# An attention and expert layer: products with values in one piece per group of heads, and no negation of row maxima

## The chip, the cores and the metric

The kernel runs on one core of a Trainium2 chip. The metric is the device time of one execution in microseconds; the median of several executions is given.

## The reference

One transformer layer on x of 8 images (batch entries) by 512 rows by 128 channels. Attention has 16 heads of 8 channels, with relative positions: each score gets two more terms that depend on the clipped distance of query and key. After it comes a layer of 8 experts, two for each row, and a shared one.

```python
h = layernorm(x) * (1 + ca) + sa
scores = einsum('bhqd,bhkd->bhqk', Q, K) * scale
scores = scores + c2p + p2c          # gathered by clip(k - q + 64, 0, 127)
probs = softmax(scores, axis=-1)     # exp(s - max(s)) / sum
ctx = einsum('bhqk,bhkd->bhqd', probs, V)
x = x + ga * (ctx @ Wo.T + bo)
h = layernorm(x) * (1 + cb) + sb
x = x + gb * (shared_ffn(h) + sum over top-2 experts of w_e * ffn_e(h))
```

## The kernel before

The program is written by hand for each engine, with semaphores between them. The attention walks over 8 x 16 = 128 heads, in slots. Slot u does, in two halves, the work of head u and of its neighbours; here a head's place is u mod 16, its position within its image, and a group is four heads in a row (QG = 4, group g has heads 4g to 4g+3).

In each half of slot u TensorE computes the scores of two of head u's four tiles of 128 queries by 512 keys (`scores`, with the skewed position rows `winp` added by transposes, lines 486 and 489), transposes two tiles of probabilities of head u-1 (`turn_probs`, line 587), does what the place asks for (projections at place 2, the context's transposes at 4, end rows at 4, output product at 5, values at 8, ranks of the experts at 14, `h_cols` of the next image at 1), and makes raw position products for head u+4 (`raw`). At the end of a slot it may do a piece of `times_v`, the products of probabilities (`pT`) with values (`v_sb`) of a whole group, which run in four column strips of the array and are summed in one bank. Key block j of group g is four matmuls, one for each head. Blocks 0 and 1 come at the end of slot 4g+5, blocks 2 and 3 at the end of slot 4g+6. ScalarE copies the result (`copy_pv`) at the end of its slot 4g+6, and TensorE turns it in slot 4g+7 (`turn_context`).

VectorE, per half: two `score_max` (line 1134: adds the skewed rows `winc` to the scores of a PSUM bank, writes them to `score`, and reduces a row maximum into `mx`; it is one custom instruction and one that reads the accumulator), the place's work, `make_skewed` for head u+4 (line 1123: adds a mask to the raw products and writes `stage`, which SyncE's queue sends to memory and reads back skewed), and `negate` (line 1140: `neg` = -`mx` for two tiles). At place 13 VectorE chooses experts (`choose`), at 14 it computes their places (`places`).

ScalarE, per half: two `copy_probs` of head u-1 (line 806, from PSUM to `pT`), two `exp_scores` of head u (line 812, exp(score + neg)), then the place's work (copy of the context at place 4, line 831; the logarithm and exponential of the second norm at place 7, lines 835 and 837, each with its table load; the gate's exponential at 13). `exp_scores` waits for the semaphore `negs`.

GpSimd makes the masks (line 934), splits the projections into bf16 parts (lines 941 to 944), norms rows (line 926) and scatters rows to the experts (line 979). SyncE's queue issues all other transfers in program order: in slot u the skewed rows of head u+2 (lines 342 and 343) and the writes for head u+4 (line 353).

All queues run in program order. Score banks are three, banks for transposed probabilities two, `score` tiles eight.

Of the kernel before, what the change touches and what calls it, by code (L numbers as in the profile page):

```python
# [9 lines left out]
ALU = mybir.AluOpType  # L10
ACT = mybir.ActivationFunctionType
AX = mybir.AxisListType

B, T, C = 8, 512, 128
H, D = 16, 8
P = 128
NB = T // P
# [8 lines left out]
NH = B * H  # L26
QG = 4
NG = NH // QG
# [8 lines left out]
NS = 8  # L37
# [23 lines left out]
S_BANK, PT_BANK, PV_BANK, RAW, AUX = 0, 3, 5, 6, 7  # L61
# [39 lines left out]
def adaln_layer(nc, x, wq, wk, wv, wo, wpk, wpq, rel, rel_rev, cols, bv, gate_w, w_cat, tri_ones, dest, pads,  # L101
                slot_base, thresholds, lower, tile_iota, c, wmod, ident, own_head, skew_mask, index, fixed, out):
    ctx = ExitStack()
    with ctx:
        def sb(name, shape, dt=F32):
            return ctx.enter_context(nc.sbuf_tensor(name, shape, dt))

        def sem(name):
            return ctx.enter_context(nc.semaphore(name))
# [57 lines left out]
        winc = sb("winc", [P, NW * WSLOT])  # L167
        winp = sb("winp", [P, NW, NB, WIN])
        score = sb("score", [P, NS, T])
        mx = sb("mx", [P, NS])  # L170
        neg = sb("neg", [P, NS])
        pT = sb("pT", [P, NPT, NB, T])
# [68 lines left out]
        def base(b):  # L241
            return (base_lo if b < 4 else base_hi)[:, b % 4, :, :]

        ps = ctx.enter_context(nc.psum_tensor("ps", [P, 8, T], F32))
# [14 lines left out]
        p_in = [sem(f"p_in{i}") for i in range(NW)]  # L259
        s_ps, scored, negs, exps, t_ps, pt_cp, pv_ps, pv_cp = (sem(n) for n in (  # L260
            "s_ps", "scored", "negs", "exps", "t_ps", "pt_cp", "pv_ps", "pv_cp"))
        x1_done, stats2, rstd2_done, pool_chain = (sem(n) for n in ("x1_done", "stats2", "rstd2_done", "pool_chain"))
# [28 lines left out]
        def slot_count(u, n):  # L291
            return 16 * (u // n + 1)
# [191 lines left out]
        def _(pe):  # L484
# [186 lines left out]
            def slot(u):  # L671
                h, n, p = u % H, u // H + 1, u // H - 1
# [36 lines left out]
                g = (u - 5) // QG  # L709
                if 0 <= g < NG and (u - 5) % QG < 2:  # L710
                    j = 2 * ((u - 5) % QG)
                    times_v(g, j)
                    times_v(g, j + 1)

            for u in range(-H, NH + 3):
                slot(u)
# [73 lines left out]
        def _(act):  # L790
# [18 lines left out]
            def exp_scores(u, i):  # L809
                o = 4 * u + i  # L810
                act.wait_ge(negs, 2 * u + i // 2 + 1)
                act.activation(score[:, o % NS, :], score[:, o % NS, :], ACT.Exp, bias=neg[:, o % NS:o % NS + 1]).then_inc(exps, 1)  # L812

# [202 lines left out]
        def _(dve):  # L1016
# [20 lines left out]
            for i in (2, 5):  # L1037
                g = mods[:, :, i]
# [86 lines left out]

            def score_max(u, i):
                o = 4 * u + i
                dve.wait_ge(s_ps, o + 1)
                if i == 0:
                    dve.wait_ge(c_in[u % NW], slot_count(u, NW))  # L1130
                if o >= NS:
                    dve.wait_ge(t_ps, o - NS + 1)
                w0 = (u % NW) * WSLOT + (WT - P) * i + SPAN
                dve.tensor_tensor_reduce(score[:, o % NS, :], ps[:, S_BANK + o % 3, :], winc[:, w0:w0 + T], 1.0, -3.0e38,  # L1134
                                         ALU.add, ALU.max, mx[:, o % NS:o % NS + 1]).then_inc(scored, 1)

            def negate(u, half):
                o = 4 * u + 2 * half
                dve.wait_ge(scored, o + 2)
                dve.tensor_scalar(neg[:, o % NS:o % NS + 2], mx[:, o % NS:o % NS + 2], -1.0, None, ALU.mult).then_inc(negs, 1)  # L1140

# [97 lines left out]
            def slot(u):  # L1239
                h, n, p = u % H, u // H + 1, u // H - 1  # L1240
                prep, post = n < B, p >= 0
                for half in range(2):
                    if 0 <= u < NH:
                        score_max(u, 2 * half)
                        score_max(u, 2 * half + 1)
                    if half == 0:
# [25 lines left out]
                    if 0 <= u + LEAD < NH:  # L1272
                        make_skewed(u + LEAD, half)
                    if 0 <= u < NH:
                        negate(u, half)

# [142 lines left out]
```

## Time and profile before

| | |
|---|---|
| median of 3 runs | 1301.3 us (1290.73 to 1306.34) |
| profiled execution, its own time | 1306.4 us (span 1304.6) |
| mean granted TensorE clock | 0.938 |
| busy, us | TensorE 1134.3, weight loads 811.7, VectorE 792.9, ScalarE 734.1, GpSimd 615.0 |
| chain that ended last | TensorE 67%, VectorE 12%, issue 6%, ScalarE 6%, DMA 3%, GpSimd 3% |
| attention | about 96 to 1025 us of the span |

Busy is the time in which an engine executes something; the granted clock is TensorE's, as a share of 2.4 GHz. The chain is followed back from the last instruction. In the rows a name such as `ps<-pT,v_sb` is output and inputs, PE is TensorE, PEld its weight loads, DVE VectorE, ACT ScalarE, POOL GpSimd, SPq SyncE's DMA queue. A bracket at the end of a row of the timeline is the engine's idle time before it and what ended that.

### The profile page before, as it was taken

The numbers are of one execution on the slowest core, as the hardware profiler recorded it, in microseconds if no ns is written. First come the engines' busy times: TensorE is split into PE (matmuls) and PEld (weight loads), VectorE is DVE, ScalarE is ACT, GpSimd is POOL, SyncE is SP. The second block draws the span as 40 slices with busy tenths as digits, with TensorE's granted clock in tenths as the row PEclk, the third lists the DMA queues.
The fourth block names the chain that finished last, engine by engine and source line by source line (L and its number), as shares of the span: only waits on it lengthen the run. The fifth ranks groups of instructions, "written<-read, shape, count | busy, mean of one in ns | idle before, by whom it ended". The sixth has DMA issues, their size and how long they took to land.

```text
span 1304.6 us, 25333 instructions
## 1 busy us (share of the span) xinstructions
PE 1134.3 (87%) x8215; PEld 811.7 (62%) x8215; DVE 792.9 (61%) x2345; ACT 734.1 (56%) x1304; POOL 615.0 (47%) x587
## 2 busy tenths in 40 slices
PE   1329999999899999999999998999999898999990
PEld 1217666666567566666666675666666466999980
DVE  7227657658657766776677567667666464333335
ACT  3007667677567666765766676576777631333330
POOL 0546425544744665366448536562641231344445
PEclk9999979889889998988999899899999999999995
DMA  7279899799879998997999999789998324566645
GB/s 188 65 203 300 244 284 299 207 275 274 254 210 305 285 241 252 290 258 210 277 289 272 252 281 277 213 239 306 294 273 245 100 77 127 164 206 208 204 151 199
DMA packets 372591, 303.22 MB, mean 232 GB/s; under 512 B 26878, under 2 KB 360767, under 8 KB 372319
## 3 DMA queue, kind: packets, MB, share of 16 engines
q1 hardware_dynamic: 367918, 292.24, 78.8%
q0 software_dynamic: 4544, 9.38, 2.0%
q8 instruction: 68, 1.11, 0.3%
q14 instruction: 61, 0.49, 0.1%
HBM read 202.82 MB, written 100.73 MB: 233 GB/s over the span
## 4 chain that ended last, share of the span: by engine, by line
PE 67%; DVE 12%; issue 6%; ACT 6%; DMA 3%; POOL 3%; SPq 2%; DVEq 0%; POOLq 0%; ACTq 0%
PE ps L486 41%; PE ps L587 14%; PE ps L489 9%; ACT score L812 3%; POOL expert_rows L979 2%; DMA winp<-skewed 2%; DVE stage L1123 1%; DVE neg L1140 1%; POOL x_pair L926 1%; DVE score L1134 1%; PE ps L607 1%; ACT pT L806 1%; ACT L837 1%; ACT L835 1%; SPq L309 1%
## 5 line engine op out<-in xcount | busy, mean ns | idle before, releaser
L812 ACT ACTIVATE score<-score,neg 128x512 f32<-128x512 f32 x512 | 341.6, 715 | 281.3 <-DVE neg L1140 279.8
L934 POOL TENSOR_TENSOR mask_t<-mask_sb,D_sb 128x512 f32<-128x512 f32 x256 | 266.4, 1049 | 395.2 <-DVE stage L1123 395.1
L1134 DVE CUSTOM_DVE_ANT_0 score<-ps,winc 128x512 f32<-128x512 f32 x512 | 333.6, 686 | 113.3 <-PE ps L489 112.0
L806 ACT ACTIVATE pT<-ps 128x512 f32<-128x512 f32 x512 | 276.3, 586 | 68.0 <-PE ps L587 67.9
L587 PE MATMUL ps<-id_sb,score 128*128 128x128 f32 x2048 | 292.1, 288 | 22.2 <-ACT pT L806 22.2
L587 PEld LDWEIGHTS ps<-id_sb,score 128*128 128x128 f32 x2048 | 240.1, 148 | 36.0 <-issue 19.0
L489 PE MATMUL ps<-id_sb,winp 128*128 128x128 f32 (+1 forms) x1024 | 241.2, 294 | 0.0
L1123 DVE TENSOR_TENSOR stage<-ps,mask_t 128x512 f32<-128x512 f32 x256 | 176.0, 687 | 90.7 <-PE ps L486 85.0
L486 PE MATMUL ps<-k_rows,q_rows 73*128 73x320 bf16 (+3 forms) x1024 | 207.8, 285 | 5.3 <-DMA winp<-skewed 4.9
L489 PEld LDWEIGHTS ps<-id_sb,winp 128*128 128x128 f32 (+1 forms) x1024 | 140.3, 145 | 74.2 <-issue 33.4
L486 PE MATMUL ps<-pT 128*128 128x128 f32 (+1 forms) x940 | 160.9, 328 | 0.8 <-ACT pT L904 0.8
L486 PEld LDWEIGHTS ps<-pT 128*128 128x128 f32 x940 | 145.1, 192 | 13.0 <-DVE pT L1345 1.0
L486 PEld LDWEIGHTS ps<-k_rows,q_rows 73*128 73x128 bf16 x1024 | 89.2, 107 | 88.7 <-issue 61.7
L486 PE MATMUL ps<-pT,v_sb 128*32 128x512 f32 x1024 | 134.4, 646 | 0.7 <-ACT pT L806 0.7
L1006 POOL DMA_INDIRECT token_rows<-pT,to_u x78 | 74.6, 957 | 118.0 <-ACT pT L904 71.7
L979 POOL DMA_INDIRECT expert_rows<-rows,idx_u x64 | 62.6, 978 | 67.7 <-DVE idx_u L1219 49.7
L896 ACT ACTIVATE pT<-ps 128x512 f32<-128x512 f32 x39 | 23.4, 599 | 95.4 <-PE ps L486 95.4
L486 PE MATMUL ps<-table,q_rows 48*128 48x128 bf16 x512 | 53.4, 228 | 25.7 <-issue 20.0
L1140 DVE TENSOR_SCALAR neg<-mx 128x2 f32<-128x2 f32 x256 | 70.5, 275 | 0.1
L486 PE MATMUL ps<-table,k_rows 48*128 48x128 bf16 x512 | 53.8, 230 | 13.0 <-DVE stage L1123 12.8
L486 PEld LDWEIGHTS ps<-table,q_rows 48*128 48x128 bf16 x512 | 30.4, 98 | 51.5 <-issue 50.6
L486 PEld LDWEIGHTS ps<-pT,v_sb 128*32 128x32 f32 x1024 | 28.2, 114 | 51.7 <-issue 45.1
(192 smaller groups left out, 1030.3 us busy)
## 6 DMA issues: line engine op xcount, KB each, us to landing
skewed<-stage SPq DMA_DIRECT2D x256, 256.0 KB, 4.0
winc<-skewed SPq DMA_DIRECT2D x128, 512.0 KB, 4.9
winp<-skewed SPq DMA_DIRECT2D x128, 512.0 KB, 6.3
pT<-in_w_cat SPq DMA_DIRECT2D x39, 576.0 KB, 4.0
parts<-part SPq DMA_DIRECT2D x96, 128.0 KB
k_rows<-parts SPq DMA_DIRECT2D x64, 168.0 KB
q_rows<-parts SPq DMA_DIRECT2D x32, 192.0 KB
pT<-expert_rows SPq DMA_DIRECT2D x39, 130.0 KB, 2.2
```

The source lines that it names most:

```text
L486: return pe.matmul(o, l, r_, start=start, stop=stop)
L489: return pe.matmul(o, src, ident_, start=start, stop=stop, is_transpose=True)
L587: last = pe.transpose(ps[:, PT_BANK + o % 2, j * P:(j + 1) * P], score[:, o % NS, j * P:(j + 1) * P], id_sb[:, :])
L806: act.activation(pT[:, u % NPT, :, i * P:(i + 1) * P], ps[:, PT_BANK + o % 2, :].rearrange("p (n q) -> p n q", n=NB), ACT.Copy).then_inc(p ...
L812: act.activation(score[:, o % NS, :], score[:, o % NS, :], ACT.Exp, bias=neg[:, o % NS:o % NS + 1]).then_inc(exps, 1)
L896: act.activation(sil_t[t % 2][:, 0:2 * TR], ps[:, b0, :], ACT.Silu)
L934: pool.tensor_tensor(mask_t[:, 2 * (u % 2) + k, :, :], mask_sb[:, :].unsqueeze(1).to_broadcast([P, NB, P]), D_sb[:, n % 2, k, :, h].unsque ...
L979: pool.indirect_dma_start(slots_dram, bass.IndirectOffsetOnAxis(idx_u[:, k, t:t + 1], 0), rows2[:, k, t, :], None).then_inc(scattered, 16)
L1006: pool.indirect_dma_start(back_dram, bass.IndirectOffsetOnAxis(to_u[t % 4][:, s:s + 1], 0), yr[t % 3][:, s, :], None).then_inc(y_back[t % ...
L1123: dve.tensor_tensor(stage[:, u % 2, NB * k:NB * (k + 1), :], ps[:, RAW, :].rearrange("p (n s) -> p n s", n=NB), mask_t[:, 2 * (u % 2) + k, ...
L1134: dve.tensor_tensor_reduce(score[:, o % NS, :], ps[:, S_BANK + o % 3, :], winc[:, w0:w0 + T], 1.0, -3.0e38, ALU.add, ALU.max, mx[:, o % NS ...
L1140: dve.tensor_scalar(neg[:, o % NS:o % NS + 2], mx[:, o % NS:o % NS + 2], -1.0, None, ALU.mult).then_inc(negs, 1)
```

## The change

All four blocks of `times_v` of a group now stand at the end of slot 4g+6. `score_max` becomes `score_min`: it multiplies the sum by -1 and reduces the minimum, which is the negated maximum, into `low`. The exponential is taken of -1 times the stored value plus `low`. `negate`, its semaphore `negs`, and the tiles `mx` and `neg` are gone; `exp_scores` waits for `scored`, tile by tile.

```diff
                 g = (u - 5) // QG
-                if 0 <= g < NG and (u - 5) % QG < 2:
-                    j = 2 * ((u - 5) % QG)
-                    times_v(g, j)
-                    times_v(g, j + 1)
+                if 0 <= g < NG and (u - 5) % QG == 1:
+                    for j in range(NB):
+                        times_v(g, j)
...
             def exp_scores(u, i):
                 o = 4 * u + i
-                act.wait_ge(negs, 2 * u + i // 2 + 1)
-                act.activation(score[:, o % NS, :], score[:, o % NS, :], ACT.Exp, bias=neg[:, o % NS:o % NS + 1]).then_inc(exps, 1)
+                act.wait_ge(scored, o + 1)
+                act.activation(score[:, o % NS, :], score[:, o % NS, :], ACT.Exp, scale=-1.0, bias=low[:, o % NS:o % NS + 1]).then_inc(exps, 1)
...
-                dve.tensor_tensor_reduce(score[:, o % NS, :], ps[:, S_BANK + o % 3, :], winc[:, w0:w0 + T], 1.0, -3.0e38,
-                                         ALU.add, ALU.max, mx[:, o % NS:o % NS + 1]).then_inc(scored, 1)
-
-            def negate(u, half):
-                o = 4 * u + 2 * half
-                dve.wait_ge(scored, o + 2)
-                dve.tensor_scalar(neg[:, o % NS:o % NS + 2], mx[:, o % NS:o % NS + 2], -1.0, None, ALU.mult).then_inc(negs, 1)
+                dve.tensor_tensor_reduce(score[:, o % NS, :], ps[:, S_BANK + o % 3, :], winc[:, w0:w0 + T], -1.0, 3.0e38,
+                                         ALU.add, ALU.min, low[:, o % NS:o % NS + 1]).then_inc(scored, 1)
...
-                    if 0 <= u < NH:
-                        negate(u, half)
```

On TensorE, from the end of slot 13 of an image to the end of slot 14 (the ranks are the products with `tri_sb`), the order before is:

```order
L486 MATMUL ps<-table,k_rows 128x128 x4
L486 MATMUL ps<-pT,v_sb 32x512 x8
L486 MATMUL ps<-k_rows,q_rows 128x64
...
L587 MATMUL ps<-id_sb,score 128x128 x8
L486 MATMUL ps<-ohs,tri_sb 128x32 x2
L486 MATMUL ps<-table,q_rows 128x128 x4
...
L587 MATMUL ps<-id_sb,score 128x128 x8
L486 MATMUL ps<-table,k_rows 128x128 x4
L486 MATMUL ps<-pT,v_sb 32x512 x8
```

and now:

```order
L485 MATMUL ps<-table,k_rows 128x128 x4
L485 MATMUL ps<-k_rows,q_rows 128x64
...
L586 MATMUL ps<-id_sb,score 128x128 x8
L485 MATMUL ps<-ohs,tri_sb 128x32 x2
L485 MATMUL ps<-table,q_rows 128x128 x4
...
L586 MATMUL ps<-id_sb,score 128x128 x8
L485 MATMUL ps<-table,k_rows 128x128 x4
L485 MATMUL ps<-pT,v_sb 32x512 x16
```

The eight matmuls that stood between the raw products of slot 13 and the scores of slot 14 have moved behind the raw products of slot 14, to the other eight.

On VectorE, the end of one half and the whole next one, with what each waits for, before:

```order
L1123 TENSOR_TENSOR stage<-ps,mask_t 128x512 [waits w_out0,t_made,raw_ps]
L1140 TENSOR_SCALAR neg<-mx 128x2 [waits scored]
L1134 ISA score,mx<-ps,winc 128x512 [waits t_ps,s_ps]
L1134 ISA mx 128x1
L1134 ISA score,mx<-ps,winc 128x512 [waits t_ps,s_ps]
L1134 ISA mx 128x1
L1101 COPY e_f<-ps 128x256 [waits e_parts,aux_ps]
```

and now:

```order
L1121 TENSOR_TENSOR stage<-ps,mask_t 128x512 [waits w_out0,t_made,raw_ps]
L1132 ISA score,low<-ps,winc 128x512 [waits t_ps,s_ps]
L1132 ISA low 128x1
L1132 ISA score,low<-ps,winc 128x512 [waits t_ps,s_ps]
L1132 ISA low 128x1
L1099 COPY e_f<-ps 128x256 [waits e_parts,aux_ps]
```

The negation behind the sum into `stage` is gone, and nothing else has moved. On ScalarE the order is the same, but the exponentials wait for `scored`, which comes ahead of the sum, before:

```order
L806 ACTIVATE pT<-ps 128x4x128 [waits t_ps] x2
L812 ACTIVATE score<-score,neg 128x512 [waits negs] x2
L818 ACTIVATE pvc<-ps 128x512 [waits pv_ps]
L806 ACTIVATE pT<-ps 128x4x128 [waits pv_ps,t_ps]
L806 ACTIVATE pT<-ps 128x4x128 [waits t_ps]
```

and now:

```order
L804 ACTIVATE pT<-ps 128x4x128 [waits t_ps] x2
L810 ACTIVATE score<-score,low 128x512 [waits scored] x2
L816 ACTIVATE pvc<-ps 128x512 [waits pv_ps]
L804 ACTIVATE pT<-ps 128x4x128 [waits pv_ps,t_ps]
L804 ACTIVATE pT<-ps 128x4x128 [waits t_ps]
```

Only what the exponentials wait for has changed there.

## Rows read from the trace of the kernel before

**Rows 1.** Busy time by stretch, the attention: engines' busy us (instructions), clock, DMA, GB/s.

```profile
96.00:1025.00 929.00, 874.31 (x6727) 600.89 (x6725) 633.99 (x1950) 634.88 (x1100) 476.31 (x449) 0.93 0.92 261
```

**Rows 2.** Waits from 96 to 1025 us: us in total, times, longest.

```profile
ACT score L812 <- DVE neg L1140: 279.8, 160, 56.8
...
PE ps L587 <- ACT pT L806: 21.1, 16, 2.4
...
PE ps L486 <- ACT ctxT L831: 12.4, 6, 2.1
PE ps L486 <- DVE stage L1123: 11.1, 19, 1.1
...
PE ps L510 <- POOL x_pair L926: 5.6, 4, 1.9
```

**Rows 3.** Busy time by stretch, low clock: sums behind places 4 and 7, then two stretches.

```profile
sum 34.00, PE 32.66 PEld 27.63 DVE 12.59 ACT 19.89 POOL 11.75; mean PE 5.44 PEld 4.60 DVE 2.10 ACT 3.31 POOL 1.96
...
sum 47.60, PE 47.22 PEld 35.58 DVE 22.15 ACT 27.06 POOL 37.87; mean PE 6.75 PEld 5.08 DVE 3.16 ACT 3.87 POOL 5.41
...
331.10:337.90 6.80, 6.80 (x34) 2.90 (x32) 3.32 (x8) 3.75 (x6) 5.57 (x6) 0.50 1.12 288
...
433.50:436.90 3.40, 3.40 (x20) 0.59 (x16) 1.61 (x6) 3.28 (x6) 2.40 (x3) 0.50 0.90 285
```

**Rows 4.** The negation: in the page's groups (busy, mean ns), and by its tile.

```profile
L1140 DVE TENSOR_SCALAR neg<-mx 128x2 f32<-128x2 f32 x256 | 70.5, 275 | 0.1
...
L1140 DVE TENSOR_SCALAR neg<-mx x256: 154/159/4149, 95.9 to 1023.3; 128x2 f32<-128x2 f32 x128
```

**Rows 5.** Timeline at place 4: start, us taken, engine, line, what.

```profile
354.28 1.07 ACT L806 ACTIVATE pT<-ps 128x512 f32<-128x512 f32 x2
...
355.07 1.89 POOL L941 TENSOR_TENSOR part<-x_pair,one_sb 128x1024 bf16<-128x1024 f32 x1
...
355.33 1.65 DVE L1140 TENSOR_SCALAR neg<-mx 128x2 f32<-128x2 f32 x1
...
357.02 1.34 ACT L812 ACTIVATE score<-score,neg 128x512 f32<-128x512 f32 x2 [1.67 <-DVE neg L1140]
...
358.89 1.08 PE L486 MATMUL ps<-qk,ends 128*32 128x128 f32 x16 [2.06 <-ACT ctxT L831]
```

**Rows 6.** Timeline at place 7 and the start of place 8.

```profile
498.87 1.34 ACT L812 ACTIVATE score<-score,neg 128x512 f32<-128x512 f32 x2 [1.08 <-DVE neg L1140]
...
503.96 1.12 PE L587 MATMUL ps<-id_sb,score 128*128 128x128 f32 x8 [2.40 <-ACT pT L806]
```

**Rows 7.** Timeline from the end of place 13 to the end of place 14.

```profile
424.29 1.93 PE L486 MATMUL ps<-pT,v_sb 128*32 128x512 f32 x16
424.75 0.13 PEld L486 LDWEIGHTS ps<-pT,v_sb 128*32 128x32 f32 x4 [0.30 <-issue]
...
425.18 0.13 PEld L486 LDWEIGHTS ps<-pT,v_sb 128*32 128x32 f32 x4 [0.30 <-issue]
...
426.15 0.39 PE L486 MATMUL ps<-k_rows,q_rows 73*128 73x64 bf16 x2
...
429.19 0.38 PE L486 MATMUL ps<-table,q_rows 48*128 48x128 bf16 x4 [0.50 <-DVE stage L1123]
...
431.11 1.12 PE L587 MATMUL ps<-id_sb,score 128*128 128x128 f32 x8 [0.43 <-ACT pT L806]
...
433.29 0.44 PE L486 MATMUL ps<-table,k_rows 48*128 48x128 bf16 x4 [1.07 <-DVE stage L1123]
```

**Rows 8.** Loading skewed rows near place 12, and their median us to landing (400 to 430).

```profile
405.00 2.94 SPq L343 DMA_DIRECT2D winp<-skewed  x1
...
408.32 0.39 PE L486 MATMUL ps<-k_rows,q_rows 73*128 73x64 bf16 x2
...
413.73 0.38 PE L486 MATMUL ps<-k_rows,q_rows 73*128 73x64 bf16 x2
...
winp<-skewed SPq DMA_DIRECT2D x5, 512.0 KB, 7.7
```

More of the change, by code:

```diff
@@ L169, in adaln_layer @@
         score = sb("score", [P, NS, T])
-        mx = sb("mx", [P, NS])
-        neg = sb("neg", [P, NS])
+        low = sb("low", [P, NS])
         pT = sb("pT", [P, NPT, NB, T])
@@ L259, in adaln_layer @@
         p_in = [sem(f"p_in{i}") for i in range(NW)]
-        s_ps, scored, negs, exps, t_ps, pt_cp, pv_ps, pv_cp = (sem(n) for n in (
-            "s_ps", "scored", "negs", "exps", "t_ps", "pt_cp", "pv_ps", "pv_cp"))
+        s_ps, scored, exps, t_ps, pt_cp, pv_ps, pv_cp = (sem(n) for n in (
+            "s_ps", "scored", "exps", "t_ps", "pt_cp", "pv_ps", "pv_cp"))
         x1_done, stats2, rstd2_done, pool_chain = (sem(n) for n in ("x1_done", "stats2", "rstd2_done", "pool_chain"))
@@ L1124, in make_skewed, with score_min @@
                                   mask_t[:, 2 * (u % 2) + k, :, :], ALU.add).then_inc(m_done, 1)
-            def score_max(u, i):
+            def score_min(u, i):
                 o = 4 * u + i
@@ L1243, in slot @@
                     if 0 <= u < NH:
-                        score_max(u, 2 * half)
-                        score_max(u, 2 * half + 1)
+                        score_min(u, 2 * half)
+                        score_min(u, 2 * half + 1)
                     if half == 0:
```

## The prediction

> **What bounds the kernel now.** I read the table of stretches first. Over the attention, from 96 to 1025 us, TensorE is busy 874 of 929 us, while VectorE and ScalarE are each busy about 634 [rows 1]. So TensorE carries these 929 us, and an operation that leaves VectorE saves time only where TensorE waits for it, directly or over ScalarE. That is the first thing to see: all 256 negations together are 70.5 us of VectorE [rows 4], and nearly all of that is beside TensorE's work.
>
> The waits say where TensorE stands still [rows 2]. ScalarE idles 279.8 us for the negation, but that is an engine off the path. TensorE's own long waits are few and come back once per image: six for the copy of the context (12.4 us in all, each near 2.06), sixteen for ScalarE's copies of probabilities (21.1, seven of them 2.4), nineteen for VectorE's sum (11.1), four for GpSimd's normalised rows (5.6, three of them long).
>
> The third view is the granted clock by stretch [rows 3]. It is 1.00 or 0.50 of full speed (2.4 or 1.2 GHz). The low stretches begin at the end of such a wait: 34.0 us of them follow the six context waits, 47.6 us follow the seven waits of 2.4 us; after three of the GpSimd waits it is low for 6.8 us (331.1 is the first of three alike), and after three of the waits at place 14 for 3.4 us (433.5 is the first of three). TensorE is busy nearly all through them, so a low us costs about half a us: 17.0, 23.8, 10.2 and 5.1 us. A wait thus costs its length and then a debt in the clock.
>
> **The change, part by part.** *The negation at place 4.* The median negation takes 159 ns, the longest 4149, the mean 275 [rows 4]. At 355.33 it takes 1.65 us and ends when GpSimd's product (355.07 for 1.89) ends [rows 5]. ScalarE had been free since 354.28 + 1.07 = 355.35, started its exponentials at 357.02, copied the context behind them, and TensorE waited 2.06 us for that copy. Without the negation the exponentials wait only for the row reductions, which stood ahead of the negation and of the sum in VectorE's queue, and start by 355.35: at least 1.67 earlier; the same holds a head before, so ScalarE is ahead there too. I take the whole 2.06: 6 x 2.06 = -12.4 us. Bounds: 6 x 1.67 = -10.0 and -12.4.
>
> *The negation at place 7.* ScalarE begins its exponentials at 498.87, after 1.08 us of waiting for a negation, so it was free at 497.79; behind them stand two table loads and the next copies, for which TensorE waits 2.40 us at 503.96 [rows 6]. All of that queue moves up by 1.08, and the wait falls to 1.3: 7 x 1.08 = -7.6 us. Bounds: 0 (if the transposes that feed the copies came late) and -7.6.
>
> *The folding itself* costs nothing that I can find: the reduction has the same operands, with another constant and minimum for maximum, and the exponential already took a bias. If either ran longer it would be beside TensorE up to some 0.1 us an instruction. Bounds 0 and +5.
>
> *The rule on the ports.* The Trainium skill (SBUF — State Buffer, Who interferes with whom) says that VectorE in a two-port mode and GpSimd take one shared pair of ports in turn, each for a whole instruction. The trace agrees: the 1.65 us above end with GpSimd's instruction. By that rule alone every us over the bare negation goes, and VectorE gains 256 x (275 - 159) ns = 29.7 us; were all of it on the path, the sum would be 9.7 us lower than by the two places.
>
> *The products in one piece.* A piece of 8 products with values starts at 424.29 and the next scores at 426.15: 1.86 us. Its weight loads are 0.43 apart (424.75, 425.18), so the work is 4 x 0.43 = 1.72 and 0.14 is start and end [rows 7]. Sixteen in a row pay that once: 31 x 0.15 = -4.7 us. Bounds 0 and twice that.
>
> *What the moved piece had covered.* At place 13 the first piece ran while VectorE worked at the choice of experts. TensorE then waited only 0.50 us at 429.19 for the sum queued behind that chain, and 1.07 at 433.29 for the next one [rows 7]. Now it comes 1.86 us earlier to a sum that comes hardly earlier (two negations, 0.2 us): the first wait grows to about 2.2, and the piece is still owed at the end of place 14: +1.71 - 0.2 = +1.5 us in each of 7 images. In three of these images TensorE later waits 1.8 to 1.9 us for GpSimd's rows, a chain that starts at the same choice; there the delay is absorbed. Net 4 x 1.5 = +6 us. Bounds 0 and +10.5. At places 1, 5 and 9 the trace has no TensorE wait in the head that follows, and there I cost the move at nothing: TensorE's other work in the head hides it, so long as ScalarE keeps up. That cover is thin: a bare head lasts TensorE 5.41 us (408.32 to 413.73) [rows 8], and ScalarE's eight instructions in it take 2 x (1.07 + 1.34) = 4.8 [rows 5, 6].
>
> *The clock.* With no wait left at place 4 I expect the low stretches there to shrink; but place 5 has many small products, so I count half of 17.0: -8.5. At place 7 a wait of 1.3 remains; waits of 0.50, 0.43 and 1.07 close together at place 14 [rows 7] were followed by a low clock in three images and not in three, so I count a third of 23.8: -8. At places 13 and 14 the longer wait brings a low stretch to all seven images (about 7 x 2.5 = +17, half of it lying under the wait for VectorE anyway, so +9, less the 5.1 paid there today), and the three after GpSimd's wait mostly go (-7.5): together -3.6. Sum of the clock: -20 us. Bounds: 0, if no low stretch goes, and -45, if the 17.0 and 23.8 and part of the 10.2 go.
>
> **The sum.** -12.4 - 7.6 - 4.7 + 6 - 20 = -38.7 us. Against the profiled execution's own 1306.4 us that is 1267.7. The runs of before lie between 1290.7 and 1306.3 with a median of 1301.3; the profiled one is at their upper end, and since part of my sum is clock that any one run may or may not have lost, I go a little below and predict 1266 us.
>
> **The rivals.**
> 1. *The waits go, the clock does not come back.* For it: low stretches also follow the much smaller waits at place 14. Against it: they are shortest there. 1306.4 - 18.7 = 1288, against the median of before 1283 to 1288. Chance 0.2.
> 2. *The clock comes back nearly whole.* For it: the low stretches of 6.8 us and more shown here all start at a wait of 1.9 us or more. Then -18.7 - 40: 1248. Against it: 1.3 us remain at place 7. Chance 0.15.
> 3. *Nothing much changes: the next wait takes the place.* The skewed rows for a head are issued late in the heads 11 to 13: at 405.00 an issue for the head that begins at 413.73, with 7.7 us from issue to landing in that stretch, leaves 1 us [rows 8]. If TensorE reaches place 12 three us earlier it waits for them, and what was won at places 4 and 7 is given back. Against it: only two of the images are that tight. 1300, chance 0.1.
> 4. *Slower.* The first piece gave ScalarE and the loads 1.86 us in every fourth head. If TensorE waits 1.7 us in the head after it and the clock is low for 3.4 us behind each such wait, that costs 3.4 us a group, 109 us over 32 groups: 1306 - 39 + 109 = 1376. It makes the kernel slower by 2% from about 19 such groups on. Against it: ScalarE no longer idles for negations, which is worth more to it in these heads than the piece. Chance 0.05.
>
> My own case has 0.5.
>
> **How the numbers follow.** About 2% is what a measurement of this kernel can tell from no change. Faster by over 2% means under 1275: the main case mostly (0.43 of its 0.5) and rival 2 (0.15), 0.58. Within 2%: the rest of the main case, rivals 1 and 3, 0.37. Slower 0.05. The range leaves out the slow case, and the ends of rivals 2 and 3: 1245 to 1298.
>
> **What would show each step right or wrong.** At place 4, TensorE's waits for the context copy gone from the list; at place 7, the wait for the copy near 1.3 us and ScalarE's exponentials starting within 0.1 us of its last copy; one piece of 3.4 to 3.6 us for the products per group at full clock; at place 14 a TensorE wait of about 2.2 us and then one near 1.1; GpSimd's three waits gone; low clock in the attention down from about 130 us (2 x 0.07 x 929, from the granted 0.93 of [rows 1]) to 90. The prediction is wrong if the low stretches number as many as before, if new waits for skewed rows or for ScalarE stand in the heads behind places 1, 5 and 9, or if two exponentials with a scale take clearly longer than 1.34 us.

## The result, and the profile after

| | before | after |
|---|---|---|
| median of 11 runs each, run in turn | 1301.3 us (1286.7 to 1313.2) | 1280.1 us (1267.5 to 1286.1) |
| ratio, 95% interval | | 0.9887 (0.9849 to 0.9925) |
| profiled execution, its span | 1304.6 us | 1275.2 us |
| mean granted TensorE clock | 0.938 | 0.952 |
| low clock in the attention, its stretches added up | 130 us | 92 us |
| low clock in the whole kernel, profiled execution | 162 us | 122 us |
| the same, mean of 47 executions before and 11 after | 126 us | 143 us |

The change made the kernel faster by 1.1%, or 15 us by the ratio and 21 by the medians, which is within the 2% that I had named as the least that can be told. I had forecast 35 us. The time lies in the range, but the likeliest case (faster by over 2%) did not come. Some executions take over 1.5% longer than the fastest of their kernel; the medians include them, while the ratios and all means below leave them out, so a ratio can differ a little from the quotient of two medians.

A profile is one execution, and executions of one kernel lie 2 to 3% apart, with the clock. The last two rows of the table are worked out from the span and the mean granted clock of each execution: low clock is 2 x span x (1 - clock). The profile of before, at 0.938, is lower than all 47 executions that ran beside the experiments (0.943 to 0.967, mean 0.951; 15 longer ones, left out here, go down to 0.933); the profile of after, at 0.952, is the second highest of 11 (0.937 to 0.955, mean 0.944). So the two profiles show 40 us less of low clock, and the means 17 us more, with standard errors of 2.5 and 4.5 us. Span x clock estimates what the span would be at full clock, if each low us costs half a us; on average it fell from 1231 to 1207 us. The change took away waits and work; in the means the clock did not come back.

The page of after, with the costliest of its groups that the change touches:

```profile
PE 1113.2 (87%) x8215; PEld 807.3 (63%) x8215; DVE 748.4 (59%) x2089; ACT 736.9 (58%) x1304; POOL 614.5 (48%) x587
...
L810 ACT ACTIVATE score<-score,low 128x512 f32<-128x512 f32 x512 | 341.5, 721 | 79.0 <-DVE low L1132 78.8
...
L485 PE MATMUL ps<-pT,v_sb 128*32 128x512 f32 x1024 | 123.3, 624 | 0.7 <-ACT pT L804 0.7
```

The 512 exponentials take 721 ns each with their scale (715 before) and wait 79 us where they had waited 279.8 for the negation [rows 2]. VectorE is busy for 44.5 us less.

The stretch of the attention on after; the columns are those of [rows 1]:

```profile
96.00:1000.00 904.00, 856.93 (x6764) 598.23 (x6765) 588.60 (x1694) 639.19 (x1103) 478.09 (x451) 0.95 0.95 270
```

TensorE still carries it. And the waits from 96 to 1000 us (in total, times, longest), to be held against [rows 2]:

```profile
DVE stage L1121 <- DMA skewed<-stage: 25.4, 13, 3.8
...
ACT score L810 <- DVE low L1132: 23.5, 20, 2.1
...
PE ps L485 <- DVE stage L1121: 16.1, 18, 1.9
PE ps L485 <- DMA winp<-skewed: 13.2, 11, 2.3
...
PE ps L586 <- ACT pT L804: 9.8, 9, 1.2
...
PE ps L485 <- DVE ohs L1188: 6.1, 7, 1.7
```

Gone are the waits for the context copy (12.4) and for GpSimd's rows (5.6); those for the probabilities fell from 21.1 to 9.8. New is the wait for the choice of experts (`ohs`), 6.1 us. Grown are TensorE's waits for VectorE's sum, from 11.1 to 16.1, and for the skewed rows, from 3.1 us in before's same stretch to 13.2, and VectorE's wait until the stage buffer has been written out, 25.4 us:

```profile
PE ps L486 <- DMA winp<-skewed: 3.1, 3, 2.6
...
DVE stage L1123 <- DMA skewed<-stage: 1.7, 1, 1.7
```

*Place 4 of an image, timeline of after*, answering to [rows 5]:

```profile
343.04 0.59 ACT L829 ACTIVATE ctxT<-ps 128x512 f32<-128x512 f32 x1
...
344.07 0.65 PE L485 MATMUL ps<-qk,ends 128*32 128x128 f32 x16
```

The context copy ends at 343.63 and the products that read it start at 344.07 with no wait in the bracket; 2.06 us had stood there.

*Place 7*, answering to [rows 6]:

```profile
479.43 1.08 ACT L804 ACTIVATE pT<-ps 128x512 f32<-128x512 f32 x2 [1.03 <-PE ps L586]
...
480.40 1.33 ACT L810 ACTIVATE score<-score,low 128x512 f32<-128x512 f32 x2
...
485.49 1.12 PE L586 MATMUL ps<-id_sb,score 128*128 128x128 f32 x8 [1.20 <-ACT pT L804]
```

ScalarE goes from its copies straight into the exponentials, and TensorE waits 1.20 us where it had waited 2.40.

*Places 13 and 14*, answering to [rows 7]:

```profile
414.46 0.60 PE L485 MATMUL ps<-ohs,tri_sb 128*128 128x32 f32 x4 [0.75 <-DVE ohs L1188]
...
415.96 0.38 PE L485 MATMUL ps<-table,q_rows 48*128 48x128 bf16 x4 [0.90 <-DVE stage L1121]
```

The piece of products no longer lies over the choice of experts. TensorE waits 0.75 for the choice itself and 0.90 for the sum queued behind it, where 0.50 had stood. Where 1.07 had stood, at the raw products of the next half, there is none in this image now.

*Places 8 to 11*: SyncE's queue first, then VectorE and TensorE beside it.

```profile
369.42 6.68 SPq L362 DMA_DIRECT2D parts<-part  x12
376.15 3.39 SPq L367 DMA_DIRECT2D end_parts<-e_part  x6
...
380.16 1.04 SPq L352 DMA_DIRECT2D skewed<-stage  x2
...
396.67 1.12 SPq L352 DMA_DIRECT2D skewed<-stage  x2
```

```profile
384.29 0.69 DVE L1121 TENSOR_TENSOR stage<-ps,mask_t 128x512 f32<-128x512 f32 x1 [3.04 <-DMA skewed<-stage]
...
385.12 0.38 PE L485 MATMUL ps<-table,k_rows 48*128 48x128 bf16 x4 [1.01 <-DVE stage L1121]
385.44 3.64 PE L485 MATMUL ps<-pT,v_sb 128*32 128x512 f32 x32
389.01 0.39 PE L485 MATMUL ps<-k_rows,q_rows 73*128 73x64 bf16 x2
```

The 18 transfers of an image's parts are issued in one go: 6.68 + 3.39 = 10.1 us, 0.56 us each. Until 380.16 nothing written to `stage` can leave, VectorE waits 3.04 us for a free buffer at 384.29, and TensorE waits for VectorE. The same rows show the one piece: from 385.44 to the next scores at 389.01 is 3.57 us.

*Behind place 5*, in the timeline's TensorE rows:

```profile
579.31 1.09 PE L586 MATMUL ps<-id_sb,score 128*128 128x128 f32 x8
580.24 1.96 PE L485 MATMUL ps<-step_vec,qk 128*128 128x16 f32 x18
...
583.59 1.86 PE L586 MATMUL ps<-id_sb,score 128*128 128x128 f32 x8
585.38 0.60 PE L485 MATMUL ps<-table,q_rows 48*128 48x128 bf16 x4
```

and the table of stretches at the same place in two images:

```profile
583.60:587.00 3.40, 3.40 (x19) 2.60 (x18) 3.33 (x14) 2.11 (x4) 3.17 (x5) 0.50 1.13 283
...
696.30:706.50 10.20, 10.20 (x51) 5.34 (x53) 5.39 (x19) 4.83 (x8) 6.06 (x8) 0.50 0.99 256
```

TensorE is busy all the time and waits for nothing, and yet is granted half the clock: eight transposes that take 1.09 us at 579.31 take 1.86 at 583.59. The low stretch begins at 583.6, 3.4 us after the start of 18 products of 16 columns; between these and the next head no products with values stand any more.

### The profile page after: what moved, and what is told of

It reads as the page before. It is cut to its first block, busy times and chain, and to the rows that moved or that the text cites. A ratio compares the mean times of both kernels' runs of the same rounds, so it can differ in the third digit from the quotient of the medians.

```text
span 1275.2 us, 25077 instructions
## 1 busy us (share of the span) xinstructions
PE 1113.2 (87%) x8215; PEld 807.3 (63%) x8215; DVE 748.4 (59%) x2089; ACT 736.9 (58%) x1304; POOL 614.5 (48%) x587
## 4 chain that ended last, share of the span: by engine, by line
PE 65%; DVE 10%; DMA 9%; SPq 8%; issue 5%; ACT 2%; POOL 0%; DVEq 0%; POOLq 0%
PE ps L485 40%; PE ps L586 14%; PE ps L488 9%; DMA winp<-skewed 5%; SPq L362 3%; SPq L367 1%; DMA pT<-expert_rows 1%; DVE stage L1121 1%; DVE score L1132 1%; DMA winc<-skewed 1%; DMA skewed<-stage 1%; SPq L352 1%; PE ps L606 1%; SPq L308 1%; PE ps L750 1%
## 5 line engine op out<-in xcount | busy, mean ns | idle before, releaser
L810 ACT ACTIVATE score<-score,low 128x512 f32<-128x512 f32 x512 | 341.5, 721 | 79.0 <-DVE low L1132 78.8
L804 ACT ACTIVATE pT<-ps 128x512 f32<-128x512 f32 x512 | 280.0, 595 | 159.8 <-PE ps L586 150.4
L485 PE MATMUL ps<-pT,v_sb 128*32 128x512 f32 x1024 | 123.3, 624 | 0.7 <-ACT pT L804 0.7
L894 ACT ACTIVATE pT<-ps 128x512 f32<-128x512 f32 x39 | 23.4, 599 | 97.1 <-PE ps L485 97.1
L485 PEld LDWEIGHTS ps<-pT,v_sb 128*32 128x32 f32 x1024 | 31.1, 114 | 67.8 <-issue 63.6
L816 ACT ACTIVATE pvc<-ps 128x512 f32<-128x512 f32 x32 | 19.1, 597 | 81.8 <-PE ps L485 81.8
```

The source lines that it names most:

```text
L485: return pe.matmul(o, l, r_, start=start, stop=stop)
L804: act.activation(pT[:, u % NPT, :, i * P:(i + 1) * P], ps[:, PT_BANK + o % 2, :].rearrange("p (n q) -> p n q", n=NB), ACT.Copy).then_inc(p ...
L894: act.activation(sil_t[t % 2][:, 0:2 * TR], ps[:, b0, :], ACT.Silu)
```

## The experiments

Theories at the start. A: the folded negation brings the gain. B: the one piece brings it. C: SyncE's burst of part transfers gives part of it back, through the skewed rows. D: the transfers themselves are the limit there, whenever they are issued. E: the one piece would do better one head earlier. Every ratio is against the kernel before, run in turn with it. The median of before differed between the sets of runs (1300.6 us for e1 to e4, 1295.8 for e5 to e9, 1302.4 for e10 to e13, 1300.8 for e14 and e15), so where two experiments of different sets are compared, the difference by the ratios is given too.

**Fold alone, piece alone.**

```diff
  e1: the whole change, but
-                if 0 <= g < NG and (u - 5) % QG == 1:
-                    for j in range(NB):
-                        times_v(g, j)
+                if 0 <= g < NG and (u - 5) % QG < 2:
+                    j = 2 * ((u - 5) % QG)
+                    times_v(g, j)
+                    times_v(g, j + 1)
  e2: the kernel before, with the opposite of these lines
```

> The negation is folded, the products with values stay in two pieces. Theory A (the fold brings the gain, and the one piece costs at place 14 about what it saves elsewhere): 1280 us or up to 5 below, ratio 0.98 to 0.99; no TensorE wait for the context copy, the wait behind place 7 near 1.2 to 1.3 us, waits at place 14 near 0.5 and 1.0 as before the change, and again waits of 1 to 2 us for GpSimd's normalised rows in some images, since TensorE gets there early again. Theory B (the one piece brings the gain, the fold only removes work beside TensorE): 1300 us, ratio 0.995 to 1.0.

> The products come in one piece, the negation stays. Theory A: 1300 to 1308 us, ratio 1.0 to 1.005: the six context waits of 2.06 us and the seven of 2.4 us stand as before, the first wait at place 14 grows from 0.5 to about 2.3 us, the pieces take about 4 us less in all. Theory B: about 1285 us, ratio 0.985 to 0.99, as the whole change.

Measured: fold alone 1260.1 us, ratio 0.9693 (0.9622 to 0.9763); piece alone 1301.4 us, 1.0054 (1.0012 to 1.0097). So A stands and B fell, but A had expected 1275 to 1280 us for the fold: alone it brings 40 us, and the piece takes 20 of them away (25 by the ratios). The two do not add up. Beside the negation the one piece costs 1 us by the medians and 7 by the ratio, beside the fold 20. TensorE's waits from 96 to 1000 us, first with the fold alone, then with the piece alone:

```profile
PE ps L485 <- DMA winp<-skewed: 17.9, 12, 3.1
...
PE ps L586 <- ACT pT L805: 9.8, 9, 1.2
PE ps L509 <- POOL x_pair L925: 5.2, 3, 1.8
```

```profile
PE ps L587 <- ACT pT L805: 23.1, 23, 2.4
...
PE ps L486 <- ACT ctxT L830: 6.5, 6, 1.1
```

With the piece alone the context wait is 1.1 us at most and 6.5 in all, where 12.4 had stood and A had expected no change. The wait for the skewed rows belongs to the fold (17.9 us without any one piece). It is what comes next once TensorE reaches these heads earlier. What goes with the piece is GpSimd's wait, and with it alone the clock is 0.92 in this stretch. The profiles of e1 and e2 are the longest of their executions (1272.2 and 1316.2 us), so their clocks are on the low side:

```profile
96.00:1000.00 904.00, 852.06 (x6486) 588.15 (x6488) 614.89 (x1858) 613.00 (x1056) 468.77 (x442) 0.92 0.92 263
```

**The burst of transfers spread; the piece a head earlier.**

```diff
  e3: the whole change, and (the comments behind # are added here)
-                if h == 8 and n < B:
-                    parts_to_dram(n)
+                if h in (6, 7, 8) and n < B:
+                    parts_to_dram(n, h - 6)   # 0: six of the queries, 1: six of the keys, 2: six ends
  e4: the whole change, and
-                if 0 <= g < NG and (u - 5) % QG == 1:
+                if 0 <= g < NG and (u - 5) % QG == 0:
```

> The whole change, and the 18 transfers of projected parts that SyncE's queue issues in one go at place 8 (10.1 us of issue, 369.4 to 379.5 in the changed kernel) are issued six each at places 6, 7 and 8. Theory C (what the change wins up to place 8 is given back because this queue is late with the skewed rows): TensorE's waits for skewed rows (13.2 us, 11 times) fall under 4 us, VectorE's sums no longer wait 3 us for a write at place 9, the low clock behind them goes, 1262 to 1270 us, ratio 0.97 to 0.976. Rival D (the transfers themselves are the limit, at 340 to 380 GB/s in those heads, wherever they are issued): waits for skewed rows stay above 9 us, 1277 to 1283 us.

> The fold, and the one piece of 16 at the end of the group's slot 4g+5 in place of 4g+6, so that at place 13 it lies over the choice of experts. Theory E (the cover at place 13 is what the one piece cost): TensorE's waits at place 14 fall from 0.76 and 0.90 us to under 0.5 together, but GpSimd's rows are then waited for again at place 1, 1.7 to 3 us in most images, since that chain also starts at the choice: net 1272 to 1282 us, ratio 0.98 to 0.985. If the late piece costs nothing beyond what is absorbed there, the same as the changed kernel, 1278 to 1283.

Measured: e3 1251.7 us, 0.9654 (0.9603 to 0.9705). Its waits in the same stretch:

```profile
DVE stage L1122 <- DMA skewed<-stage: 0.7, 1, 0.7
...
PE ps L486 <- DMA winp<-skewed: 1.4, 3, 1.1
```

25.4 us of VectorE's waiting and 13.2 of TensorE's are down to 0.7 and 1.4 with the same 18 transfers: it was their issue in one go, not their bytes. C stands and D fell; the burst cost 28 us (1280.1 - 1251.7; 30 by the ratios), 10 to 18 more than C had expected.

e4 1283.3 us, 0.9873 (0.9825 to 0.9922), no better than the change. TensorE's waits in it have a new entry:

```profile
PE ps L485 <- DMA winp<-skewed: 18.0, 12, 4.4
PE ps L509 <- POOL x_pair L924: 17.1, 5, 3.5
```

A piece that ends a head earlier also uncovers GpSimd's rows: five waits, up to 3.5 us each. The waits for the choice and for the sum did fall as E had said, from 22.2 to 6.9 us, but the new ones take as much back. E fell.

**What the negation cost: its order or its length.** H: ScalarE's exponentials came late because the negation stood behind the sum in VectorE's queue. I: they came late because GpSimd stretched the negation. e5 has no negation but keeps the order of waiting.

```diff
  e5: the whole change, and
             def exp_scores(u, i):
                 o = 4 * u + i
                 act.wait_ge(scored, o + 1)
+                if i % 2 == 0 and u + LEAD < NH:
+                    act.wait_ge(m_done, 2 * (u + LEAD) + i // 2 + 1)
```

> The whole change, but the exponentials of a half wait, as the negation made them, for VectorE's sum of that half; the negation itself and its stalls behind GpSimd stay gone. Theory H (what the fold wins is the order: exponentials no longer queue behind the sum): the wait behind place 7 is 2.3 to 2.4 us again in 7 places, the context wait comes back at about 0.4 us, 1290 to 1298 us, ratio 0.99 to 1.0. Theory I (it wins by the negation's stalls behind GpSimd, 29.7 us in all): the context wait is gone, 1278 to 1284 us, ratio 0.985 to 0.99, as the whole change.

Measured: 1286.7 us, 0.9946 (0.9911 to 0.998). With the old order put back, and no negation, about half of the change's 1.1% is gone (the intervals of the two ratios touch). The ratio is within what H had expected, the time 3 us under it. TensorE's waits and the timeline at place 4:

```profile
PE ps L586 <- ACT pT L804: 18.9, 11, 2.4
...
PE ps L485 <- ACT ctxT L831: 3.3, 6, 0.6
```

```profile
461.75 1.34 ACT L812 ACTIVATE score<-score,low 128x512 f32<-128x512 f32 x2 [0.56 <-DVE stage L1123]
...
463.62 0.65 PE L485 MATMUL ps<-qk,ends 128*32 128x128 f32 x16 [0.56 <-ACT ctxT L831]
```

Place 7 is wholly the order: 2.4 us, as before. Place 4 is mostly the length: of 2.06 us the order gives back 0.56, and the other 1.5 were the negation stretched to 1.65 us while GpSimd multiplied. TensorE thus waited for the stretched negations some 9 us (six times 1.5), and not the 29.7 us of all negations. The Trainium skill (SBUF — State Buffer, Who interferes with whom) says that VectorE in a two-port mode and GpSimd lock each other out of their shared ports for a whole instruction. The trace agrees in that the two end within 0.02 us of each other (356.98 and 356.96) [rows 5].

**Where the one piece loses its 20 us.** The expectations of these runs name two further theories, F and G, of where it does; neither named the place that was then found.

```diff
  e7: two pieces for every group (lines of e1), and the transfers spread (lines of e3)
  e8, e9: the whole change, no spread, and (the comment behind # is added here)
-                if 0 <= g < NG and (u - 5) % QG == 1:
-                    for j in range(NB):
+                if 0 <= g < NG and (u - 5) % QG < 2:
+                    part_ = (u - 5) % QG
+                    if g % QG == 2:      # e8: places 13 and 14; e9 has 1: places 9 and 10
+                        js = (0, 1) if part_ == 0 else (2, 3)
+                    else:
+                        js = () if part_ == 0 else (0, 1, 2, 3)
+                    for j in js:
```

> The fold, products in two pieces, and the part transfers spread over places 6 to 8. Theory F (the one piece costs its 20 us against the fold alone at SyncE's burst, because it leaves the heads behind place 8 bare): with the burst spread the number of pieces hardly matters, 1247 to 1256 us, ratio 0.96 to 0.967, like the one piece with the spread (1251.7). Theory G (it costs at places 13 and 14, where it uncovers the choice of experts): two pieces stay better by 10 us or more also here, 1233 to 1242 us, ratio 0.948 to 0.956.

> The whole change, but the group whose pieces come at places 13 and 14 keeps two. Theory G: nearly all of the 20 us come back, 1262 to 1266 us, ratio about 0.97, and the waits at place 14 fall to 0.5 and 1.5 us. Theory F: no more than 5 us come back, 1275 to 1280 us, ratio 0.984 to 0.988, since TensorE then waits for GpSimd's rows at place 1 instead.

> The whole change, but the group whose pieces come at places 9 and 10, right behind SyncE's burst, keeps two. Theory F: most of the 20 us come back, 1262 to 1268 us, ratio about 0.97; VectorE's waits for skewed writes (25.4 us in the changed kernel) fall to near the 11.1 us of the fold alone. Theory G: 1276 to 1282 us, ratio 0.984 to 0.989.

Measured: e7 1230.7 us, 0.9508 (0.9459 to 0.9557). The one piece costs 21.0 us with the transfers spread (1251.7 - 1230.7; 19 by the ratios) and 20.0 without (25 by the ratios): most of its loss has nothing to do with the burst, so F fell. e8 1268.7 us, 0.9814 (0.9758 to 0.9871), between what G and F had expected; e9 1275.5 us, 0.9879 (0.9824 to 0.9933). Places 13 and 14 give back 9 us by the ratios (11 by the medians), places 9 and 10 only 1 (5), less than the intervals can tell. More than the waits, it is the clock that differs. The attention in e3 and in e7:

```profile
96.00:1000.00 904.00, 874.91 (x6886) 604.20 (x6885) 600.95 (x1720) 651.42 (x1123) 484.43 (x458) 0.96 0.95 273
```

```profile
96.00:1000.00 904.00, 872.27 (x6957) 598.50 (x6955) 612.61 (x1776) 656.57 (x1130) 488.69 (x462) 0.99 0.96 274
```

In 904 us a granted 0.96 is about 2 x 0.04 x 904 = 72 us of low clock, 0.99 about 18. In e3 the stretches behind place 5 alone add up to 34 us, and TensorE is busy in all of it:

```profile
456.20:466.40 10.20, 10.20 (x51) 5.41 (x53) 5.41 (x19) 4.82 (x8) 6.07 (x8) 0.50 1.09 317
...
sum 34.00, PE 34.00 PEld 20.95 DVE 24.58 ACT 20.09 POOL 23.93; mean PE 6.80 PEld 4.19 DVE 4.92 ACT 4.02 POOL 4.79
```

**Theory J: the clock behind place 5.** The half piece stood right behind the 18 thin products at the end of place 5; moved away, it leaves them and a bare head (one without products with values) in a row. Four runs on top of e3, each with two pieces at some places only.

```diff
  e3 with the lines of e8, and
-                    if g % QG == 2:
+                    if g % QG in (0,):      # e10: places 5 and 6
+                    if g % QG in (2,):      # e11: places 13 and 14
+                    if g % QG in (0, 2):    # e12: both
+                    if g % QG in (1, 3):    # e13: places 1 and 2, 9 and 10
```

> The fold and the spread transfers; one piece, except that the group whose pieces come at places 5 and 6 keeps two. Theory J (at place 5 the first piece keeps the clock up behind 18 products of 16 columns; without it the clock falls there with no wait at all): the low stretches of 6.8 us behind place 5 go, those behind place 14 stay, about 10 of the 21 us between one piece (1251.7) and two (1230.7) come back: 1239 to 1245 us, ratio 0.957 to 0.962. Theory G (only the cover at places 13 and 14 counts): 1248 to 1254 us, ratio 0.963 to 0.968.

> As before, but the group at places 13 and 14 keeps two. Theory J together with a part for the cover at place 13: 1238 to 1244 us, ratio 0.956 to 0.961, low stretches behind place 14 mostly gone and those behind place 5 still there. Theory G: all 21 us come back, 1229 to 1234 us, ratio 0.95 to 0.953.

> As before, with two pieces for both of these groups and one for the two others. Theory J with the part for place 13: nothing is missing, 1228 to 1233 us, ratio 0.948 to 0.953, low clock in the attention under 30 us. If something else is lost in the bare heads behind places 1 and 9: 1238 us or more.

> The control: two pieces for the groups at places 1 and 9 only. Theories J and G both: as with one piece, 1248 to 1254 us, ratio 0.963 to 0.968. If each piece simply serves as a cushion for the head behind it, wherever it stands: half of the 21 us, 1239 to 1243 us.

| on top of e3 (1251.7) | us | ratio, interval | low clock |
|---|---|---|---|
| e10, two pieces at place 5 | 1233.2 | 0.9493 (0.9442 to 0.9545) | 41 |
| e11, at 13 | 1242.3 | 0.9544 (0.9489 to 0.9598) | 65 |
| e12, at 5 and 13 | 1229.1 | 0.9449 (0.9396 to 0.9502) | 31 |
| e13, at 1 and 9 | 1262.2 | 0.9688 (0.9627 to 0.9749) | 109 |

Low clock is added up stretch by stretch from 95 to 1020 us; e3 has 78. From e3 to e10 it falls by 37 us, and the time by 18.5 (21 by the ratios). TensorE's waits are nearly the same in both (29 and 27 us). The six low stretches that e10 keeps all start within 3 us of the ranks of the experts at place 14; none is left behind place 5. e10 came out 6 us faster than J had expected, e11 and e12 as expected, and e13 8 us slower than either theory had said (by the ratio 1 us). TensorE's rows of the timeline behind place 5, e3 and then e10:

```profile
565.03 1.96 PE L486 MATMUL ps<-step_vec,qk 128*128 128x16 f32 x18
566.92 0.39 PE L486 MATMUL ps<-table,k_rows 48*128 48x128 bf16 x4
...
568.38 1.51 PE L587 MATMUL ps<-id_sb,score 128*128 128x128 f32 x8
569.82 0.60 PE L486 MATMUL ps<-table,q_rows 48*128 48x128 bf16 x4
```

```profile
555.52 1.96 PE L486 MATMUL ps<-step_vec,qk 128*128 128x16 f32 x18
...
557.74 1.93 PE L486 MATMUL ps<-pT,v_sb 128*32 128x512 f32 x16
...
560.73 1.03 PE L587 MATMUL ps<-id_sb,score 128*128 128x128 f32 x8
```

With the half piece behind the thin products the eight transposes take 1.03 us, at full clock; without it 1.51 and then, in the following half, 1.97.

The other traces agree. Added up over the images, the low clock that starts within 4 us of the first thin product at place 5 is 0 to 3.4 us in all eight kernels that have products with values right behind them (before, e1, e4, e7, e10, e12, e14, e15), and 10 to 48 us in all eight that don't (e8 10, e5 10, e9 17, after 20, e11 21, e3 34, e2 41, e13 48). J stands. The same count behind the ranks at place 14 (starts within 6 us) is 0 to 14 us where products with values stand at the end of place 13 (before 10), and 27 to 48 us where they don't (after 31). There the one piece uncovers a wait and a low clock together; with two pieces, part of the low clock comes back behind the waits for GpSimd's rows.

A bare head alone isn't enough to bring the clock down: e3 has bare heads at places 1 and 9 too, and no low stretch there. And e13, which takes these away, is not faster than e3 but 10 us slower (4 by the ratios, whose intervals overlap). Its waits for the sum, the probabilities and the ranks stand at 9.7, 9.8 and 6.2 us, as in e3 (10.3, 9.8, 6.2), and what differs is the clock, 0.94:

```profile
96.00:1000.00 904.00, 876.59 (x6805) 598.74 (x6803) 594.61 (x1710) 644.64 (x1112) 477.21 (x451) 0.94 0.96 272
```

Its low clock is longer behind place 5 (48 us where e3 has 34) and behind place 14 (48 where e3 has 38), and 14 us are new 24 us behind the thin products. Why two pieces at places 1 and 9 do that stays open.

**Place 5 alone, in the changed kernel.**

```diff
  e14, e15: the whole change, no spread, the lines of e8, and
-                    if g % QG == 2:
+                    if g % QG in (0,):      # e14: places 5 and 6
+                    if g % QG in (0, 2):    # e15: also 13 and 14
```

> The whole change as it is, without the spread of transfers, but the group at places 5 and 6 keeps two pieces. If the lost clock behind place 5 is the larger part of what the one piece costs also here: 1264 to 1270 us, ratio 0.973 to 0.979 against 0.989 of the whole change. If here, with the queue's burst at place 8 still the limit, the time is given back there: 1274 to 1280 us, ratio 0.982 to 0.988.

> As e14_split_at_5, with two pieces also for the group at places 13 and 14. If places 5 and 13 together are the whole cost of the one piece: as the fold alone (1260 us, ratio 0.969), 1256 to 1264 us. If the bare heads behind place 9, where the skewed rows come late, cost too: 1266 us or more.

Measured: e14 1257.4 us, 0.9734 (0.9667 to 0.9801); e15 1260.7 us, 0.9718 (0.966 to 0.9775). Two pieces at that one place win back 22.7 us (20 by the ratios), all that the one piece costs as far as the intervals can tell (e1 is 1260.1, 0.9693). I had expected 10 to 16. What place 13 gives cannot be added to it: e15 is no faster than e14.

e12, with the fold, the spread transfers and two pieces where thin products or the choice of experts stand, is the fastest, 5.5% under the kernel before; e10, and e7, which only keeps the two pieces and spreads the transfers, are as fast within the intervals.

**Waits and clock apart.** Means over the executions of a kernel, in us; both columns are estimates worked out from span and granted clock as in the section on the result.

| | executions | span x clock | low clock |
|---|---|---|---|
| before | 47 | 1231 | 126 |
| after | 11 | 1207 | 143 |
| e1, fold alone | 4 | 1216 | 76 |
| e2, piece alone | 11 | 1225 | 153 |
| e14, after with two pieces at place 5 | 4 | 1213 | 82 |
| e3, after with the transfers spread | 6 | 1191 | 116 |
| e10, e3 with two pieces at place 5 | 6 | 1196 | 72 |
| e7, fold and spread, two pieces | 6 | 1202 | 54 |

The fold takes away 15 us of waits and 50 us of low clock. The one piece takes away another 9 us of waits and work and brings 67 us of low clock back. Two pieces at place 5 alone give up 4 to 6 us of the first and win 61 (e14) and 44 us (e10) of the second.

## Why the prediction was wrong, point by point

- *Place 4, -12.4 us.* Right: the wait is gone in all six places. Two causes made it up, 0.56 the order and 1.5 the stretched negation.
- *Place 7, -7.6 us.* Right: 2.40 to 1.20 us. I had said 1.3.
- *The folding at nothing.* Right: 721 ns an exponential where it was 715 before. That is 3 us over 512 of them, within my bounds, and beside TensorE.
- *One piece, -4.7 us.* The piece itself was right, 3.57 us within 3.4 to 3.6.
- *Place 13, +6 us.* Right in its kind, too large in size. I had expected waits of 2.2 and then 1.1 us; they are about 0.75 and 0.90 in six of the images. The first now ends with the choice itself, since no piece lies over it. With the burst out of the way, the one piece adds 5.6 us of waits for the choice and the sum (16.5 in e3, 10.9 in e7) and takes away the 5.2 for GpSimd's rows, a net of +0.4.
- *GpSimd's waits gone.* Right, and e1 shows that it is the piece that removes them (5.2 us with two pieces).
- *The clock, -20 us.* Wrong, and it is the term of the sum in which the miss lies. Low clock in the profiled execution came out at 92 us, where I had said 90, but that is luck, since the profile of after is one of its best in the clock and that of before one of its poor ones. In the means low clock went from 126 to 143 us, and the 20 us did not come. The terms of waits and work held: -18.7 us by my sum, and span x clock fell by 24. The fold did free the clock, by more than I had counted (50 us of it in e1, and I had counted 33, twice the 8.5 and the 8); the piece took all of it back.
- *"At places 1, 5 and 9 ... I cost the move at nothing."* **This is the step that failed**, and through it the clock's term. I looked there for a wait, found none in the head that follows, and took the cover for complete. Behind place 5 there is none of over 0.6 us today either. (Behind place 9 there are five, 0.8 to 1.95 us for VectorE's sum, of which the 1.01 above is one; none is left in e3, so they belong to the burst.) What the half piece covered at place 5 was the clock: it stood between 18 thin products and the next head. e10 and e14 show it with and without the burst, 18.5 and 22.7 us (21 and 20 by the ratios). My sum held the piece, with everything around it, at -4.7 + 6 - 3.6 = -2.3 us; measured it is +20. That is 22.3 us.
- *The fold alone.* Without the piece's terms my sum is -12.4 - 7.6 - 8.5 - 8 = -36.5 us. Measured alone it is -40.5 (e1), 4.0 more. The two together account for the miss: 22.3 - 4.0 = 18.3 us, where the sum of -38.7 and the measured -21.2 (1301.3 to 1280.1) are 17.5 apart. The fold's own sum is met in part by luck. It left out the burst: with the transfers spread, the fold alone brings 65 us (e7, 1295.8 to 1230.7) and not 40.

The rivals. Rival 1, the waits go and the clock does not come back, is what the means show; I had given it a chance of 0.2. It gave 1283 to 1288 us, and 1280.1 came. Only the pair of profiles, where low clock in the attention falls by 38 us, seems to speak against it. What it did not name is why: the clock came back with the fold and was lost again behind the thin products. Rival 2 (1248), the clock comes back nearly whole, is nearer to the fold alone (1260.1). Rival 3, the skewed rows: its mechanism came true and I had priced it at a chance of 0.1. TensorE's wait for them went from 3.1 to 13.2 us, and spreading the transfers brings 28 us. But I had put it down to a tight margin at heads 11 to 13 of two images, and it is the burst of issues at place 8 of every image. This loss is already in the fold's own -40.5, where the same waits stand, so it doesn't tell the two pieces from one. But my sum had no term for it. Whether spreading the transfers would win as much in the kernel before was not tried. Rival 4, bare heads with 1.7 us of waiting each, did not come: no waits for ScalarE or the loads stand behind places 1, 5 or 9, and those for VectorE's sum behind place 9 are the burst's. The price it gave for low clock behind a bare head (3.4 us a group) was at the right place for one group in four, and its cause, a wait, was not.

## What to carry to other kernels

When a piece of wide products is moved, ask not only which wait it covered but which thin products it stood behind: the clock is a cost of its own, and can fall where TensorE does not wait. Take its change from many executions and not from one profile: here the two profiles showed 40 us less low clock, and the means 17 us more. When waits are taken away, look in the queue that issues the transfers for bursts that the waits had hidden, and spread them: here that was worth more than the change itself. And measure the parts of a change apart: the fold alone won 3.1% where both together won 1.1%.

## What the runs showed of the hardware

- The granted clock fell to 0.50 within 4 us of the start of 18 products of 16 columns each (1.96 us), with no wait of TensorE in the 20 us before (e3, 548.4 to 568.8). 1.93 us of products with 512 columns right behind the thin ones kept it at 1.00 (e10).
- From e3 to e10, 37 us less of low clock went with 18.5 us less of time. Among the executions of one kernel a further low us went with only 0.28 to 0.42 us of span (the slope of span over low clock in the five kernels with ten or more executions: before 0.28, after 0.33, e2 0.34, e5 0.37, e4 0.42).
- 18 small transfers issued in one go occupy the issuing queue for 10.1 us; the same transfers in sixes at three places took away 12 us of TensorE's waits and 28 us of the whole.
- A negation of 128x2 values took 1.65 us beside a product on GpSimd, where the median is 0.16 [rows 4, 5].
